# Pair products of a recommendation tower: unpadded groups of 27 features x 4 samples, whole-block eviction, diagonal blocks read out by DMA

## What was changed

The slots lose their padding: a group is now 27 features x 4 samples, feature-major, and its product with itself a 108 x 108 block whose row and column indices are feature x 4 + sample. ScalarE copies whole blocks, one copy for each PSUM tile, into a `products` that holds one tile of samples instead of two. The scratch DMAs take the diagonal blocks: for each sample place g of the four, every fourth partition from g on, and the part g of the columns. Each tile of samples is written by 8 DMAs and read by 15, in every step, and an eviction of a tile's first groups waits until the tile before has been written. Two memsets of padding go, and `weighted` shares the memory of `hid2`.

```diff
-SLOT_PAD = 32
-PROD_ROWS = (QUADS - 1) * SLOT_PAD + FEATURES
+PROD_ROWS = FEATURES * QUADS
...
-        features = sb("features", [128, TILES, GROUPS, QUADS, SLOT_PAD], fp32)
+        features = sb("features", [128, TILES, GROUPS, FEATURES, QUADS], fp32)
...
-        products = sb("products", [128, FEATURES, COLS], fp32)
+        products = sb("products", [128, QUADS, FEATURES, GROUPS], fp32)
...
-        weighted = sb("weighted", [128, STEP], fp32)
+        weighted = hid2[:, 0, :]
...
-        scratch = nc.dram_tensor("scratch", (128, WRAP, COLS), fp32, kind="Internal").ap()
+        scratch = nc.dram_tensor("scratch", (TILES, QUADS, FEATURES + 1, WRAP, GROUPS), fp32, kind="Internal").ap()
...
-        def write_scratch(queue, tiles, written):
-            src, dst = tile_block(products, FEATURES, tiles), tile_block(scratch, WRAP, tiles)
-            queue.dma_start(dst[:, 0:FEATURES, :], src).then_inc(written, 16)
-            queue.dma_start(dst[:, FEATURES:WRAP, :], src[:, 0:SHIFTS, :]).then_inc(written, 16)
+        def write_scratch(queue, t, written):
+            for g in range(QUADS):
+                own = products[g:PROD_ROWS:QUADS, g, :, :]
+                queue.dma_start(scratch[t, g, 0:FEATURES, 0:FEATURES, :], own).then_inc(written, 16)
+                queue.dma_start(scratch[t, g, 0:FEATURES, FEATURES:WRAP, :], own[:, 0:SHIFTS, :]).then_inc(written, 16)
...
             def step(s, par, kind):
...
+                to_scratch(s, 0)
                 if kind in (SECOND, INNER):
                     finish_y(s, kind)
...
                 load_bottom(s)
                 if kind != CLOSING:
-                    to_scratch(s)
-                    for c in range(CHUNKS):
-                        read_scratch(sp, ALL_TILES, c, pairs_loaded)
+                    for t in range(TILES):
+                        if t > 0:
+                            to_scratch(s, t)
+                        for c in range(CHUNKS):
+                            read_scratch(sp, t, c, pairs_loaded)
...
             def copy_products(s, q, kind):
                 t, u = divmod(q, USES)
-                if q == 0 and first(s):
-                    act.wait_ge(padded, 1)
-                elif q == 0:
-                    act.wait_ge(scratch_written, s * 32)
+                if u == 0 and not (q == 0 and first(s)):
+                    act.wait_ge(scratch_written, (s * TILES + t) * (16 * TILE_WRITES))
+                    if t == 0:
+                        act.wait_ge(pairs_loaded, s * (16 * PAIR_LOADS))
                 act.wait_ge(prods_full, s * (TILES * USES) + q + 1)
...
-                for g in range(QUADS):
-                    quad = slice(SLOT_PAD * g, min(SLOT_PAD * (g + 1), PROD_ROWS))
-                    last = nc.scalar.copy(dst[quad, :, m0:m0 + GROUPS_PER_USE],
-                                          prods[q % 2][quad, :, FEATURES * g:FEATURES * (g + 1)]
-                                          .rearrange("p m j -> p j m"))
-                last.then_inc(prods_free, 1)
+                m0 = GROUPS_PER_USE * u
+                nc.scalar.copy(products[0:PROD_ROWS, :, :, m0:m0 + GROUPS_PER_USE],
+                               prods[q % 2][0:PROD_ROWS, :, 0:PROD_ROWS].rearrange("p m (j g) -> p g j m", g=QUADS)
+                               ).then_inc(prods_free, 1)
...
                 for j in range(GROUPS_PER_USE):
-                    group = features[:, t, GROUPS_PER_USE * u + j, :, :]
-                    last = nc.tensor.matmul(prods[q % 2][0:PROD_ROWS, j, 0:QUADS * FEATURES],
-                                            group.rearrange("d g f -> d (g f)")[:, 0:PROD_ROWS],
-                                            group[:, :, 0:FEATURES], start=True, stop=True)
+                    group = features[:, t, GROUPS_PER_USE * u + j, :, :].rearrange("d f g -> d (f g)")
+                    last = nc.tensor.matmul(prods[q % 2][0:PROD_ROWS, j, 0:PROD_ROWS], group, group,
+                                            start=True, stop=True)
```

More of the change, by code:

```diff
@@ L209, in build @@
         consts_ready = sem("consts_ready")
-        padded = sem("padded")
         high_ready = sem("high_ready")
@@ L234, in of_tiles @@
             return cols.rearrange("d (g t m) -> d g t m", g=QUADS, t=TILES)[:, :, tiles[0]:tiles[-1] + 1, :]
[L236 to L245, removed]
+        PAIR_LOADS = TILES * CHUNKS * READS_PER_CHUNK
+        TILE_WRITES = 2 * QUADS
         WEIGHT_LOADS = 4
@@ L257, in shared_bank, with read_scratch @@
             return shared[place % 2 if first(s) else (par * (NP + len(MLP)) + len(MLP) + place) % 2]
-        def write_scratch(queue, tiles, written):
-            src, dst = tile_block(products, FEATURES, tiles), tile_block(scratch, WRAP, tiles)
-            queue.dma_start(dst[:, 0:FEATURES, :], src).then_inc(written, 16)
-            queue.dma_start(dst[:, FEATURES:WRAP, :], src[:, 0:SHIFTS, :]).then_inc(written, 16)
[L265 to L269, removed]
+        def write_scratch(queue, t, written):
[3 more added lines that the diff above has]
+                queue.dma_start(scratch[t, g, 0:FEATURES, FEATURES:WRAP, :], own[:, 0:SHIFTS, :]).then_inc(written, 16)
+        def read_scratch(queue, t, c, loaded):
+            by_quad = scratch[t, :, :, :, :].rearrange("g i j m -> g (i j m)")
+            one_on = WRAP * GROUPS + GROUPS
             for part, shift, i0, n in PAIR_READS[c]:
-                start = tiles[0] * GROUPS * WRAP + i0 * one_on + shift * cols
-                src = by_quad[:, start:start + n * one_on].rearrange("g (i x) -> i g x", i=n)[:, :, 0:cols]
-                dst = of_tiles(x1[part:part + n, 1 + c, :], tiles).rearrange("q g t m -> q g (t m)")
+                start = i0 * one_on + shift * GROUPS
+                src = by_quad[:, start:start + n * one_on].rearrange("g (i x) -> i g x", i=n)[:, :, 0:GROUPS]
+                dst = x1[part:part + n, 1 + c, :].rearrange("d (g t m) -> d g t m", g=QUADS, t=TILES)[:, :, t, :]
                 queue.dma_start(dst, src).then_inc(loaded, 16)
@@ L340, in _ @@
                 if t == 0:
-                    pool.wait_ge(scratch_written, STEPS * 32)
+                    pool.wait_ge(scratch_written, ((STEPS - 1) * TILES + 1) * (16 * TILE_WRITES))
                 else:
-                    pool.wait_ge(last_scratch_written, 32)
-                read_scratch(pool, [t], BY_POOL, last_pairs_loaded[t][BY_POOL])
+                    pool.wait_ge(last_scratch_written, 16 * TILE_WRITES)
+                read_scratch(pool, t, BY_POOL, last_pairs_loaded[t][BY_POOL])
         @block.sync
@@ L383, in _, with to_scratch @@
                              ).then_inc(w1_loaded[(c + 1) % 2], 16)
[L385 to L390, removed]
+            def to_scratch(s, t):
+                sp.wait_ge(prods_free, s * (TILES * USES) + (t + 1) * USES)
+                write_scratch(sp, t, scratch_written)
+                sp.wait_ge(scratch_written, (s * TILES + t + 1) * (16 * TILE_WRITES))
             def step(s, par, kind):
@@ L404, in step @@
                 if kind != CLOSING:
-                    to_scratch(s)
-                    for c in range(CHUNKS):
-                        read_scratch(sp, ALL_TILES, c, pairs_loaded)
+                    for t in range(TILES):
[3 more added lines that the diff above has]
+                            read_scratch(sp, t, c, pairs_loaded)
                 else:
-                    to_scratch(s, [0])
                     for t in range(TILES):
                         if t == 1:
-                            sp.wait_ge(last_scratch_written, 32)
+                            sp.wait_ge(last_scratch_written, 16 * TILE_WRITES)
                         for c in range(CHUNKS):
                             if c != BY_POOL:
-                                read_scratch(sp, [t], c, last_pairs_loaded[t][c])
+                                read_scratch(sp, t, c, last_pairs_loaded[t][c])
                     finish_y(s, kind)
@@ L452, in copy_shared @@
                 if what == "pick":
-                    ins = nc.scalar.copy(features[:, :, :, :, NG + n].rearrange("d t m g -> d g t m"),
-                                         src.rearrange("d (g t m) -> d g t m", g=QUADS, t=TILES))
+                    ins = nc.scalar.copy(features[:, :, :, NG + n, :].rearrange("d t m g -> d (t m) g"),
+                                         src.rearrange("d (g x) -> d x g", g=QUADS))
                 elif what == "h1":
@@ L469, in copy_turned @@
                 width = turn_width(q)
-                dst = features[:, t, :, :, TURN_WIDTH * n:TURN_WIDTH * n + width].rearrange("d m g f -> d g m f")
-                nc.scalar.copy(dst, turned[q % 2][:, 0:width, :].rearrange("d f (g m) -> d g m f", g=QUADS)
+                dst = features[:, t, :, TURN_WIDTH * n:TURN_WIDTH * n + width, :]
+                nc.scalar.copy(dst, turned[q % 2][:, 0:width, :].rearrange("d f (g m) -> d m f g", g=QUADS)
                                ).then_inc(turned_free, 1)
```

(10 more changed lines are left out.)

## What the kernel has to compute

```python
e = jnp.stack([tbl_0[ids[:, 0]], ..., tbl_26[ids[:, 26]]], axis=1)      # (2048, 27, 128)
interactions = jnp.einsum('bfd,bgd->bfg', e, e).reshape(B, F * F)
x = interactions[:, TRIL_IDX]                                           # 351 pairs i > j
z = jnp.concatenate([r_bottom_mlp_out, x], axis=1)
h = jnp.concatenate([z, r_bottom_mlp_out], axis=1)                      # 607 columns
h = jnp.maximum(h @ W_top1 + b_top1, 0.0)                               # 512
h = jnp.maximum(h @ W_top2 + b_top2, 0.0)                               # 256
y = h @ W_top3
```

## The kernel as it stood

| | before |
|---|---|
| median of 3 runs | 428.61 us |
| profiled execution, its own time | 428.45 us |
| its span in the profile | 426.6 us |
| TensorE matmul busy | 367.4 us (86%) |
| TensorE weight load busy | 348.9 us (82%) |
| GpSimd busy | 302.1 us (71%) |
| VectorE busy | 203.7 us (48%) |
| ScalarE busy | 194.5 us (46%) |
| chain of work that ended last | GpSimd 67%, issue 23%, TensorE 7% |

### One profiled run, no edit

The page is one execution under the profiler, slowest core; times in us unless marked ns, Lnnn a source line. Parts: engine busy times, 40 slices in busy tenths (PEclk is TensorE's granted clock), DMA queues, the critical chain, the costliest instruction groups (busy, mean ns, idle before and its releaser), DMA issues.

```text
span 426.6 us, 7991 instructions
## 1 busy us (share of the span) xinstructions
PE 367.4 (86%) x2880; PEld 348.9 (82%) x2880; DVE 203.7 (48%) x619; ACT 194.5 (46%) x465; POOL 302.1 (71%) x329
## 2 busy tenths in 40 slices
PE   0506898999999799999998899969999999867997
PEld 0506798989898799989997899869999999867885
DVE  6266654870469005960489007940289107930030
ACT  1122566437453356437453555426453645334623
POOL 5777777777777777777777777777777777774220
PEclk9967899999999899999999999999999999998999
DMA  6655362651253322641264224442153414421310
GB/s 191 186 169 169 99 222 63 199 158 55 57 191 101 132 55 65 207 157 50 56 202 129 95 57 138 136 148 55 49 193 88 145 50 152 124 68 38 120 38 0
DMA packets 30635, 49.14 MB, mean 115 GB/s; under 512 B 19047, under 2 KB 21065, under 8 KB 29584
## 3 DMA queue, kind: packets, MB, share of 16 engines
q1 hardware_dynamic: 19311, 27.53, 18.4%
q0 software_dynamic: 10048, 20.07, 18.3%
q10 hardware_dynamic: 1248, 1.18, 0.9%
HBM read 38.26 MB, written 10.49 MB: 114 GB/s over the span
## 4 chain that ended last, share of the span: by engine, by line
POOL 67%; issue 23%; PE 7%; DMA 1%; ACT 1%; POOLq 1%; ACTq 0%; DVE 0%
POOL rows L313 66%; PE prods L733 3%; PE shared L682 2%; PE prods L651 1%; PE shared L651 1%; DMA rows<-in_tbl,gids 1%; DMA gids_all<-in_gather_ids 1%; ACTq L263 0%; POOL gids L324 0%; PE shared L705 0%; PE turned L717 0%; POOLq L322 0%; ACT products L488 0%; ACT hid L456 0%; DVE weighted L582 0%
## 5 line engine op out<-in xcount | busy, mean ns | idle before, releaser
L313 POOL DMA_INDIRECT rows<-in_tbl,gids x304 | 293.4, 965 | 92.3 <-issue 91.3
L597 DVE TENSOR_SCALAR onehot<-pids,row_id 125x256 fp32r<-125x256 int32 x512 | 160.3, 388 | 29.2 <-PE shared L641 25.5
L641 PE MATMUL shared<-onehot,halves 125*128 125x256 f32 x1024 | 142.4, 294 | 32.8 <-ACT features L453 16.7
L641 PEld LDWEIGHTS shared<-onehot,halves 125*128 125x128 f32 x1024 | 130.6, 197 | 39.5 <-ACT features L453 17.8
L733 PEld LDWEIGHTS prods<-features 128*123 128x123 f32 x1024 | 117.9, 194 | 7.0 <-issue 4.8
L733 PE MATMUL prods<-features 128*123 128x108 f32 x1024 | 120.6, 279 | 2.9 <-ACT features L471 1.7
L488 ACT COPY products<-prods 32x216 f32<-32x216 f32 (+1 forms) x256 | 84.4, 330 | 53.3 <-PE prods L733 51.1
L453 ACT COPY features<-shared 128x256 f32<-128x256 f32 x64 | 39.1, 611 | 79.5 <-PE shared L641 78.0
L578 DVE TENSOR_SCALAR weighted<-hid,w_sb 128x256 f32<-128x256 f32 x8 | 2.8, 352 | 131.1 <-ACT hid L458 131.1
L717 PE MATMUL turned<-ident,rows 128*128 128x128 f32 x304 | 47.3, 276 | 18.1 <-DMA rows<-in_tbl,gids 18.1
L471 ACT COPY features<-turned 128x512 f32<-128x512 f32 (+1 forms) x80 | 46.3, 580 | 17.3 <-PE turned L717 17.2
(11 more groups left out here) (25 smaller groups left out, 50.4 us busy)
## 6 DMA issues: line engine op xcount, KB each, us to landing
pids<-in_pick_ids SPq DMA_DIRECT2D x8, 1024.0 KB
scratch<-products SPq DMA_DIRECT2D x7, 864.0 KB, 3.7
rows<-in_tbl,gids POOLq DMA_INDIRECT x304, 2.5
rows<-in_tbl SPq DMA_DIRECT2D x8, 500.0 KB
scratch<-products SPq DMA_DIRECT2D x7, 416.0 KB, 4.5
x<-scratch SPq DMA_DIRECT2D x84, 27.0 KB
x<-in_bottom_t SPq DMA_DIRECT2D x8, 128.0 KB
hid<-in_w_pairs SPq DMA_DIRECT2D x3, 234.0 KB
```

Source lines behind the costliest of these rows:

```text
L313: pool.indirect_dma_start(rows[:, par, t, g * DIM:(g + 1) * DIM], None, tables[f][:, :], bass.IndirectOffsetOnAxis(ap=gids[par][:, t * NG ...
L597: last = nc.vector.tensor_scalar(onehot[0:PICK_PART, (par * NP + n) % 2, c, :], pids[0:PICK_PART, n, :], row_id[0:PICK_PART, c:c + 1], Non ...
L641: last = nc.tensor.matmul(dst, halves[0:PICK_PART, n, half, c * DIM:(c + 1) * DIM], onehot[0:PICK_PART, (par * NP + n) % 2, c, :], start=( ...
```

## Timing with the edit

New time over old: 1.0359, so slower.

The changed kernel takes 443.37 us (median of 4 runs, 442.63 to 444.78) against 428.12 us of the kernel before in the same runs: 1.0359 times as long, 95% interval 1.0323 to 1.0396. That is 15.25 us slower; the forecast was 434.5 us with a range of 430.5 to 440.

What follows compares the result with a forecast made beforehand. Gathers were taken to bound the kernel up to about 390 us, then the closing step: products 3.9 us later, ScalarE's issues 1.2 and clock 0.8, about 5.9 us together, gave 434.5 us, 8 times in 10 between 430.5 and 440.

Steps and rivals of the forecast that it cites:

- GpSimd's 304 gathers pace the kernel up to about 390 us, and what is saved before the last gather gains nothing: Up to about 390 us: 304 gather issues at 965 ns set the pace, so savings before the last cannot shorten the run.
- One eviction of 864 elements takes 0.9 us: ScalarE's product evictions: four copies of 330 ns for each PSUM tile become one of 864 elements, estimated at 0.9 us.
- The second tile's evictions wait until the first tile's write has landed, by the sum about 4.5 us late: Closing step: with one shared products buffer, the second tile's first eviction waits for the first tile's write; ScalarE loses about 4.5 us.
- The forecast's landing near 400.8 us: Closing step: the first tile's scratch write takes about 5.4 us instead of 3.03 and lands near 400.8 us.
- TensorE fills two product tiles meanwhile and then has two to do, so its products end about 3.9 us later: Closing step: TensorE fills two PSUM tiles during the eviction's wait, then has two left; products end about 3.9 us later.
- Eight issues, 0.39 us apart: Closing step's scratch write: eight issues in place of two, 0.39 us apart, lengthen it from 3.03 to about 5.4 us.
- ScalarE's eight issues, put at 1.2 us more than the two of before: Closing step, second tile's write: ScalarE issues eight for two before evicting layer 1, roughly 1.2 us more.
- Perhaps 0.8 us for TensorE's clock: Closing step: TensorE's clock drops in the new gap, costing perhaps 0.8 us.
- In the inner steps the small transfers fit beside the gathers: Inner steps: the additional small transfers should fit beside the gathers.
- The way to end not slower: Closing step: eight writes overlap, landing in 3 us, and product tiles shorten 0.2 us each: 428.5 us; within 0.3% 0.09, faster 0.06.

## Review

### Why the prediction was right in direction and wrong in size

The forecast was slower, 434.5 us; the kernel took 443.37. The main cause of the measured outcome is the closing step's scratch writes, eight DMAs a tile from partitions four apart, at 0.68 us each on SyncE and 0.73 us on ScalarE, in a place where everything waits for them: first the second tile's evictions, through the memory that the two tiles now share, then layer 1's evictions, behind ScalarE's own issues. With a memory for the second tile in the closing step and with the rows of a write in neighbouring partitions, and nothing else altered, the changed kernel took 429.23 us, 1.0032 times the kernel before (1.0008 to 1.0056), where it had been 1.0359. Point by point:

- *GpSimd's 304 gathers pace the kernel up to about 390 us, and what is saved before the last gather gains nothing.* Right: ScalarE lost 37 us of busy time (194.5 to 157.2 us) and the product matmuls 11 us (120.6 to 109.4), and the kernel was not shorter for it.
- *One eviction of 864 elements takes 0.9 us.* Right, 0.88 us.
- *The second tile's evictions wait until the first tile's write has landed, by the sum about 4.5 us late.* The mechanism was right: with a second memory for that tile the kernel took 434.42 us, 9 us less. The size failed. ScalarE stood idle 7.3 us, 6.7 us more than with the second memory, because the write took 7.3 us from first issue to landing, where 5.4 were forecast. (The forecast's landing near 400.8 us is 0.4 us short of its own terms, 395.79 plus 5.4; it comes out if the first issue, too, is earlier by the shorter eviction, which was not said.)
- *TensorE fills two product tiles meanwhile and then has two to do, so its products end about 3.9 us later.* The two and the two were right. The last five tiles took 16.3 us from first to last in place of 8.9, so they ended 7.5 us later, 2.2 of them by the clock.
- *Eight issues, 0.39 us apart.* **This is the step that failed.** The price was read from writes of 128 neighbouring partitions (0.34 and 0.42 us long). A write of 27 partitions with a step of four takes 0.68 us on SyncE and 0.73 us on ScalarE to issue, and the next one follows 0.73 and 0.76 us behind it. Made of 27 neighbouring partitions it took 0.32 us, 0.37 us apart, and the kernel 436.18 us, within 2 us of the forecast. ScalarE's eight issues, put at 1.2 us more than the two of before, came to 4.6 us more (6.6 against 2.0; of the 2.0, one issue alone took 1.64, which was not in the rows that the forecast went by).
- *Perhaps 0.8 us for TensorE's clock.* Too little: it was about 4.2 us. The 6.1 us hole ahead of the last two product tiles and the 5.3 us hole inside layer 1 were each followed by a stretch with a granted clock of 0.57 and 0.55, close to the lower of its two levels, 1.2 of 2.4 GHz. Two product tiles took 5.49 us instead of 3.29 (as two in a row take in an inner step of the same kernel), and 24 matmuls of layer 1 took 5.16 us instead of 3.13. With the writes issued from two queues the hole inside layer 1 shrank to 1.7 us, with a second memory and neighbouring partitions together to 2.1 us, and those 24 matmuls took 3.13 us; with neighbouring partitions alone it was 1.8 us and the clock fell all the same, to 0.68. Why it fell there is not shown.
- *In the inner steps the small transfers fit beside the gathers.* Right: the kernel with a second memory and neighbouring partitions keeps them all, and is 0.3% from the kernel before. The opening step has a wait of 7.1 us in the same place, but the gathers did not wait for it: GpSimd's idle time ahead of them is 92.3 us in all, as before.
- *The way to end not slower: writes that overlap and land in 3 us, and product tiles shorter by 0.2 us with 108 columns of weights.* Half of it came: with the second memory five tiles without a hole took 7.76 us in place of 8.87, 0.22 us a tile. The other half did not: the eight issues went out one behind another, 0.73 us apart, and the write landed 7.3 us after the first of them. The 428.5 us that this way was to give stood without a sum.

What adds up: behind the last gather the profile of the changed kernel loses 7.0 us up to the last eviction (the wait, and two tiles at the low clock), 4.6 us by ScalarE's issues and 2.0 us in layer 1, 13.6 us together. The forecast had 5.9. The other 2.4 of the 16.0 us between the two spans lay ahead of the last gather, and 2.3 of them ahead of the first scratch write. Five kernels altered from these two, with the same gathers, issued the last one anywhere from 387.97 to 390.13 us (391.98 in the changed kernel), so the 2.4 us are put down to the spread, which is argued and not shown.

### What to carry to other kernels

Behind the last load, count a DMA write by its issues and not by its bytes: here eight in a row, 0.73 us apart, outweighed the 37 us of ScalarE work that the change saved under the gathers' cover. Price an access pattern by a row with the same partition step. Where the sequencer that issues also evicts, give some of the issues to another queue (here that took the kernel to 436.89 us); to put the evictions first is another way, which no run here tried. A shared buffer that is harmless in the inner steps can be most of the bill in the closing one (9 of 15 us here), and a long hole that it tears in TensorE's row can be paid again in clock.

### What the runs showed of the hardware

A write of 27 partitions four apart took 0.684 us to issue on SyncE, and 0.322 us with the partitions next to one another, at equal bytes, rows and packets. In three of the four blocks of such writes that ScalarE issued, the first issue was longer than the others, which took 0.71 to 0.75 us: 1.31 us in the changed kernel and in the one with a second memory, 1.57 us for the first tile in the one with two queues; for the second tile there, 9.5 us behind the first, all four took 0.73 us. Holes of 3.6, 5.3 and 6.1 us in TensorE's row were followed by granted clocks of 0.64 (the kernel before with eight writes a tile), 0.55 and 0.57 (the changed kernel). Holes of 1.2, 1.7 and 2.1 us ahead of layer 1's second half were followed by 1.00 (the kernel before, the one with two queues, the one with a second memory and neighbouring partitions) and one of 1.8 us by 0.68 (neighbouring partitions alone), so a short hole is no safeguard. An eviction of 128 x 256 elements of features on ScalarE took 0.373 us where four elements at a time lie together at the destination, and 0.677 us with the same source order where each lies by itself (neighbouring partitions); in the kernel before, which also reads its source in another order, it took 0.611 us.
